# First attention of a four-stage block: rows and queries of batches 0 and 1 made in the set-up, between value products in four banks

## The diff under test

The steps xt, xs, q0, q1 and qs and the moves qw, k0, qr and k1 become functions (make_query, round_query, split_query, move_queries) with unchanged bodies, which both the set-up and the slots call. The set-up calls them for batches 0 and 1: TensorE transposes the rows ahead of value products 0 and 6 and makes the queries ahead of value products 3 and 9; VectorE and ScalarE have matching places. Value products rotate over four banks instead of two. Batch 0's moves and the loads of the first feed-forward weights are issued in the set-up's SyncE queue, and the rows of batch 2 are loaded and normalised there. On GpSimd the first ln_inverse comes ahead of the clearing of the values, and three bias additions now stand at the head of its queue in the pipeline. Slots -3 and -2 are gone.

```diff
@@ -235,6 +346,8 @@
             KJ = [(i, c, n0, n) for i, (n0, n) in enumerate(KN) for c in range(C)]
             k_banks = [T0, T1, MX, PV, O0, O1]
             NKB = len(k_banks)
+            v_banks = [S0, S1, O0, O1]
+            QUERY_AT = [0, 6]
 
             W_PARTS = [slice(inner, 2 * inner), slice(2 * inner, 3 * inner), slice(0, inner)]
             w_of = {part: [kv[:, :, n * inner:(n + 1) * inner] if n < 2 else w[:] for n in range(3)]
@@ -261,12 +374,22 @@
                 sp.dma_start(bqk[:, 1, :], bk).then_inc(small_in, 16)
                 sp.dma_start(bv_all[:], bv).then_inc(small_in, 16)
                 load(sp, 1, 1)
+                sp.wait_ge(x_loaded[0], 16)
+                load(sp, 2, 0)
 
                 sp.wait_ge(k_cleared, 2)
                 for part, (keys, ready) in enumerate(((k_hi, k_rounded), (k_lo, k_done))):
                     sp.wait_ge(ready, len(KJ))
                     sp.dma_start(keys_dram[part].rearrange("b r c s -> r b (c s)"),
                                  keys[:].bitcast(F32).rearrange("r b c s -> r b (c s)")).then_inc(kb_stored, 16)
+                for what in ("qw", "k0", "qr", "k1"):
+                    move_queries(sp, what, 0, 0)
+                sp.wait_ge(kb_stored, 32)
+                for n, w in enumerate(("w_gate", "w_up")):
+                    sp.dma_start(fw[:, n * FW:(n + 1) * FW].rearrange("p (f d) -> p f d", d=D),
+                                 ffn[w].rearrange("(f p) d -> p f d", p=P)).then_inc(fw_in, 16)
+                sp.dma_start(fw[:, 2 * FW:3 * FW].rearrange("p (o f) -> p o f", o=DC),
+                             ffn["w_down"].rearrange("(o p) f -> p o f", p=P)).then_inc(fw_in, 16)
 
             @block.gpsimd
             def _(pool):
@@ -279,11 +402,13 @@
                 pool.memset(pick[:].bitcast(F32), 0.0).then_inc(cleared, 1)
                 pool.memset(kb[:].bitcast(F32), 0.0).then_inc(cleared, 1)
                 pool.memset(mt[:].bitcast(F32), 0.0).then_inc(cleared, 1)
+                ln_inverse(pool, 0)
                 pool.memset(values[:], 0.0).then_inc(v_cleared, 1)
                 pool.wait_ge(v_cleared, 1)
 
                 pool.memset(values[:, :, :, d:DV], 1.0).then_inc(v_cleared, 1)
-                ln_inverse(pool, 0)
+                ln_inverse(pool, 1)
+                ln_inverse(pool, 2)
 
             @block.scalar
             def _(act):
@@ -301,12 +426,16 @@
                 act.activation(tg[:], gate_raw[:], ACT.Tanh).then_inc(g_done, 1)
                 act.wait_ge(cleared, 1)
                 act.activation(pick[0:HEADS, :, :], pick_raw[:], ACT.Copy).then_inc(picked, 1)
+                ln_normalise(act, 0)
                 for n, (_, c, n0, nn) in enumerate(KJ):
                     act.wait_ge(k_sum, n + 1)
                     act.activation(k_hi[:, n0 // S:(n0 + nn) // S, c, 0:S],
                                    k_banks[n % NKB][:, 0:nn].rearrange("p (b s) -> p b s", s=S), ACT.Identity,
                                    bias=bqk[:, 1, c:c + 1]).then_inc(k_rounded, 1)
-                ln_normalise(act, 0)
+                for b in range(2):
+                    round_query(act, "xt", b, b)
+                    ln_normalise(act, b + 1)
+                    round_query(act, "q1", b, b)
 
                 act.activation(warm[:], gate_raw[:], ACT.Exp)
 
@@ -336,8 +465,13 @@
                         op1=ALU.subtract).then_inc(k_done, 1)
                 dve.wait_ge(v_cleared, 2)
                 for b in range(B):
+                    if b in QUERY_AT:
+                        split_query(dve, "xs", QUERY_AT.index(b), QUERY_AT.index(b))
+                        ln_moments(dve, QUERY_AT.index(b) + 1, (QUERY_AT.index(b) + 1) % 2)
+                    if b - 3 in QUERY_AT:
+                        split_query(dve, "qs", QUERY_AT.index(b - 3), QUERY_AT.index(b - 3))
                     dve.wait_ge(v_sum, b + 1)
-                    src = (S0, S1)[b % 2][0:S, 0:inner].rearrange("p (h v) -> p h v", h=HEADS)
+                    src = v_banks[b % 4][0:S, 0:inner].rearrange("p (h v) -> p h v", h=HEADS)
                     dve.tensor_tensor(values[0:S, b, :, 0:d], src,
                                       bv_all[0:S, :].rearrange("p (h v) -> p h v", h=HEADS),
                                       ALU.add).then_inc(v_done, 1)
@@ -357,21 +491,25 @@
                                             kc == 0, kc == DC - 1)
                     last.then_inc(k_sum, 1)
 
-                pe.wait_ge(w_split, 2)
+                pe.wait_ge(w_split, len(W_PARTS))
                 for b in range(B):
-                    if b >= 2:
-                        pe.wait_ge(v_done, b - 1)
+                    if b in QUERY_AT:
+                        pe.wait_ge(k_done, 1)
+                        make_query(pe, "xt", QUERY_AT.index(b))
+                    if b - 3 in QUERY_AT:
+                        make_query(pe, "q0", QUERY_AT.index(b - 3))
+                        make_query(pe, "q1", QUERY_AT.index(b - 3))
+                    if b >= 4:
+                        pe.wait_ge(v_done, b - 3)
+                    elif b >= 2:
+                        pe.wait_ge(k_done, b + 3)
                     for kc in range(DC):
-                        last = three_passes(nc, (S0, S1)[b % 2][0:S, 0:inner],
+                        last = three_passes(nc, v_banks[b % 4][0:S, 0:inner],
                                             c_hi[:, kc, b * S:(b + 1) * S], c_lo[:, kc, b * S:(b + 1) * S],
                                             kv_hi[:, kc, inner:2 * inner], kv_lo[:, kc, inner:2 * inner],
                                             kc == 0, kc == DC - 1)
                     last.then_inc(v_sum, 1)
 
-        xt_hi = sb("xt_hi", [P, DC, T], F32R)
-        xt_lo = sb("xt_lo", [P, DC, T], F32R)
-        q_hi = sb("q_hi", [P, 2, C, T], F32R)
-        q_lo = sb("q_lo", [P, 2, C, T], F32R)
         maxima = sb("maxima", [P, TT, HEADS])
         prob = sb("prob", [P, 4, 2, T])
         vb = sb("vb", [P, 2, HEADS, PITCH])
...
@@ -469,8 +598,6 @@
                         step(what, b, par)
 
 
-            slot(-3, 1, ahead=False, front=False, middle=False, back=False, end=False)
-            slot(-2, 0, front=False, middle=False, back=False, end=False)
             slot(-1, 1, middle=False, back=False, end=False)
             slot(0, 0, back=False, end=False)
             slot(1, 1, end=False)
...
+                elif what in AHEAD:
+                    move_queries(sp, what, b, par)
...
-            add_bias(pool, 0)
+            for b in range(3):
+                add_bias(pool, b)
             slots(pool, POOL_SLOT, step, POOL_EARLY)
```

More of the change, by code:

```diff
@@ L209, in add_bias @@
             last.then_inc(biased, 1)
+        xt_hi = sb("xt_hi", [P, DC, T], F32R)
+        xt_lo = sb("xt_lo", [P, DC, T], F32R)
+        q_hi = sb("q_hi", [P, 2, C, T], F32R)
+        q_lo = sb("q_lo", [P, 2, C, T], F32R)
+        xt_ready, xt_rounded, xt_split = sem("xt_ready"), sem("xt_rounded"), sem("xt_split")
+        q_ready, q_rounded, q_split = sem("q_ready"), sem("q_rounded"), sem("q_split")
+        q_moved, kb_moved, vb_moved = ([sem(f"{x}{par}") for par in range(2)] for x in ("q_moved", "kb_moved", "vb_moved"))
@@ new lines, in stacked_attention, with wait_turn @@
+        sp_passed, scores, fw_in = sem("sp_passed"), sem("scores"), sem("fw_in")
+        q_stored = [sem("q_stored0"), sem("q_stored1")]
+        Q_MOVES, K_MOVES = 2, 6
+        ffn = env["ffn_weights"]
+        FW = HID0 * D // P
+        fw = keys_then_fw[:, 0:3 * FW]
+        def wait_turn(eng, moved, each, b, par):
+            if isinstance(b, int):
+                eng.wait_ge(moved[par], (b // 2 + 1) * each)
+            else:
+                eng.wait_ge(moved[par], (b - par) * (each // 2) + each)
@@ new lines, in move_queries @@
+        def move_queries(sp, what, b, par):
+            if what in ("k0", "k1"):
+                a = int(what[1])
+                if a == 0 and isinstance(b, int) and b == 0:
+                    sp.wait_ge(kb_stored, 32)
+                    sp.wait_ge(cleared, 3)
+                if not (isinstance(b, int) and b < 2):
+                    sp.wait_ge(scores, (b - 2) * PAIRS + PAIRS // 2 * (a + 1))
+                    sp.sem_inc(sp_passed, 1)
+                for group in range(3):
+                    rows = slice(32 * group + d * a, 32 * group + d * (a + 1))
+                    src = keys_dram[group // 2, bass.ds(b, 1), a * P // 2:(a + 1) * P // 2, :, :]
+                    sp.dma_start(kb[rows, par, a, :, :].bitcast(F32).rearrange("r p s -> r (p s)"),
+                                 src.rearrange("o (r j) c s -> r (o j c s)", j=J)).then_inc(kb_moved[par], 16)
+            elif what == "qw":
+                sp.wait_ge(q_split, b + 1)
+                sp.sem_inc(sp_passed, 1)
+                if not (isinstance(b, int) and b < 2):
+                    wait_turn(sp, q_moved, 16 * Q_MOVES, b - 2, par)
+                for part, q in enumerate((q_hi, q_lo)):
```

(86 more changed lines are left out.)

## The computation

```python
def _L0_xattn_ref(x, context, Wq, bq, Wk, bk, Wv, bv, Wo, bo):
    q = x @ Wq.T + bq
    k = context @ Wk.T + bk
    v = context @ Wv.T + bv
    ...  # 16 heads of depth 16
    scores = jnp.einsum('bhtd,bhcd->bhtc', q, k) / jnp.sqrt(jnp.asarray(d, x.dtype))
    attn = jax.nn.softmax(scores, axis=-1)
    out = jnp.einsum('bhtc,bhcd->bhtd', attn, v)
    ...
    return out @ Wo.T + bo

x = x + jnp.tanh(g_xattn[0]) * _L0_xattn_ref(_layernorm(x, axis=-1), ctx_1024, ...)
x = x + jnp.tanh(g_ffn[0]) * _L0_ffn_ref(_layernorm(x, axis=-1), ...)
x = x + jnp.tanh(g_xattn[1]) * _L1_xattn_ref(_layernorm(x, axis=-1), ctx_1024, ...)
x = x + jnp.tanh(g_ffn[1]) * _L1_ffn_ref(_layernorm(x, axis=-1), ...)
```

## Baseline

| what | value |
| --- | --- |
| median of 3 runs | 1094.6 us (1093.14 to 1094.95) |
| profiled execution, its own time | 1098.77 us |
| span of the profiled execution | 1097.0 us |
| mean granted TensorE clock | 0.919 of full speed |
| TensorE (PE) busy | 935.3 us, 85% |
| VectorE (DVE) busy | 784.8 us, 72% |
| ScalarE (ACT) busy | 616.9 us, 56% |
| GpSimd (POOL) busy | 245.0 us, 22% |

### Profiler output for the unedited kernel

The page is one execution under the profiler, slowest core; times in us unless marked ns, Lnnn a source line. Parts: engine busy times, 40 slices in busy tenths (PEclk is TensorE's granted clock), DMA queues, the critical chain, the costliest instruction groups (busy, mean ns, idle before and its releaser), DMA issues. The chain is left out here.

```text
span 1097.0 us, 20133 instructions
## 1 busy us (share of the span) xinstructions
PE 935.3 (85%) x6641; PEld 828.3 (76%) x6641; DVE 784.8 (72%) x1580; ACT 616.9 (56%) x1063; POOL 245.0 (22%) x436
## 2 busy tenths in 40 slices
PE   6589999999289998700699975999999998999998
PEld 5468888887168876500589964999999987998888
DVE  5358888876348889979889733777777768766671
ACT  4157777766167689969667434566666543222230
POOL 4223333321299000000022210111111104111210
PEclk9689999999679999955699986999999988999999
DMA  6845555541323167688222566755655510001001
GB/s 188 235 126 146 144 144 144 145 126 40 114 79 154 77 190 242 222 274 282 94 85 104 167 179 145 170 123 124 124 122 124 116 39 1 20 21 35 23 19 39
DMA packets 100356, 135.69 MB, mean 124 GB/s; under 512 B 42678, under 2 KB 76470, under 8 KB 97606
## 3 DMA queue, kind: packets, MB, share of 16 engines
q1 hardware_dynamic: 99382, 132.61, 42.9%
q10 hardware_dynamic: 608, 1.18, 0.5%
q0 software_dynamic: 304, 1.10, 0.3%
HBM read 69.73 MB, written 45.82 MB: 105 GB/s over the span
## 5 line engine op out<-in xcount | busy, mean ns | idle before, releaser
L2654 ACT ACTIVATE f_h<-bank,f_b 128x512 f32<-128x512 f32 x64 | 43.4, 691 | 112.9 <-PE bank L43 65.1
L41 PE MATMUL bank<-f_xt_hi,f_w_all 128*128 128x512 f32 x192 | 79.0, 412 | 9.7 <-DMA f_xt_lo<-x_spill 7.7
L685 DVE TENSOR_REDUCE a_maxima<-bank 128x4 f32<-128x308 f32 x128 | 60.3, 471 | 29.2 <-PE bank L769 27.8
L610 ACT ACTIVATE a_prob<-bank 77x512 f32<-77x512 f32 x128 | 72.3, 589 | 11.3 <-PE bank L794 10.9
L42 PE MATMUL bank<-f_xt_lo,f_w_all 128*128 128x512 f32 x192 | 77.4, 403 | 0.0
L43 PE MATMUL bank<-f_xt_hi,f_w_all 128*128 128x512 f32 x192 | 77.1, 402 | 0.0
L43 PE MATMUL bank<-f_w_hi,f_h_lo 128*128 128x256 f32 x256 | 72.4, 283 | 0.0
L42 PE MATMUL bank<-f_w_lo,f_h_hi 128*128 128x256 f32 x256 | 72.3, 282 | 0.0
L41 PE MATMUL bank<-f_w_hi,f_h_hi 128*128 128x256 f32 x256 | 72.0, 281 | 0.0
L791 PE MATMUL bank<-a_stack,a_kb 96*77 96x256 f32 x256 | 70.7, 300 | 0.6 <-ACT a_mt L603 0.5
L41 PE MATMUL bank<-f_d_hi,f_w_all 128*128 128x256 f32 (+1 forms) x224 | 64.6, 288 | 5.3 <-DVE f_w_all L2187 3.8
(11 more groups left out here) (317 smaller groups left out, 3129.1 us busy)
## 6 DMA issues: line engine op xcount, KB each, us to landing
u_spill<-f_ubuf SPq DMA_DIRECT2D x48, 256.0 KB, 2.4
f_w_all<-u_spill SPq DMA_DIRECT2D x24, 512.0 KB, 4.6
a_stack<-a_queries SPq DMA_DIRECT2D x16, 512.0 KB, 4.8
a_q_max<-a_q_hi SPq DMA_DIRECT2D x30, 256.0 KB, 4.4
a_kb<-a_key_spill SPq DMA_DIRECT2D x96, 77.0 KB, 2.6
xres<-in_x SPq DMA_DIRECT2D x16, 256.0 KB, 4.2
a_queries<-a_q_hi SPq DMA_DIRECT2D x16, 256.0 KB, 3.5
a_queries<-a_q_lo SPq DMA_DIRECT2D x16, 256.0 KB, 3.8
```

The source lines that it names most:

```text
L41: nc.tensor.matmul(out, w_hi, m_hi, start=start, stop=False)
L610: act.activation(prob[0:S, n % 4, :, :].rearrange("p a b -> p (a b)"), (S0, S1)[n % 2][0:S, :], ACT.Exp, scale=SCALE).then_inc(probs, 1)
L685: dve.tensor_reduce(maxima[:, t, 4 * k:4 * k + 4], MX[:, 0:4 * SE].rearrange("p (h s) -> p h s", s=SE)[:, :, 0:S], AX.X, ALU.max).then_inc ...
L2654: act.activation(h[:, n % 2, :], hbank[n % 4][:, :], ACT.Gelu, bias=b1[:, n:n + 1]).then_inc(h_ready, 1)
```

## Expected

Latency, not any engine, was taken as the bound: set-up ends 9.7 us later, near 41.7, yet maxima start near 43.3 instead of 49.75; 6.4 us gained less 0.4 gives 1088.6 us, range 1085.6 to 1092.2.

## Measured

Change in run time: -0.43%.

The changed kernel took 1091.17 us (median of 20 runs, 1085.74 to 1095.64), the kernel before 1095.74 us in the same comparison (20 runs): a ratio of 0.9957, 95% interval 0.9942 to 0.9971, so 3.2 to 6.4 us faster and most likely 4.6 to 4.7. The profiled execution took 1090.48 us, that of the kernel before 1098.77, which is 3 us above its median.

The account below looks back on a forecast made before the run.

Parts of the forecast that it names:

- gain of 6.0 us: Whole kernel: 6.4 us gained at the first maxima product, less 0.4 for bias additions queued on GpSimd.
- The clearing as first cost: Set-up: the 6.94 us clearing of the values moves behind the first rows' statistics, ends near 23.7; xs only then.
- The chain of the two queries: Set-up: xs to end of qs takes 6.0 us per query; batch 0's ready near 29.8, batch 1's at 37.3.
- VectorE evicts nothing while it waits for a query: Set-up: after the second query three value products to make and four to evict, at 0.70 pitch, ending near 40.2.
- batch 0's queries and keys would hold nothing: Before the first maxima: batch 0's queries, stored from about 30, arrive near 40 and delay nothing.
- The clock in the set-up: Set-up: about 1.5 us added for value products at TensorE's lower clock, so the set-up ends near 41.7.
- What is given back behind the set-up: Behind the set-up: 0.4 us of the gain lost to bias additions queued on GpSimd.
- case for slower: 1.2 GHz from 30 us, set-up ending near 46, weights delaying batch 3's statistics and maxima: 1097 us; slower given 0.04.
- Later slots are full and should shift whole: Slots behind the lead-in: they start earlier by the gain and keep their lengths.

## Afterwards

### Why the prediction was right, and where a step missed

**Main cause of the outcome.** The kernel before made the queries of batches 0 and 1 in the open, one after the other, each 7.46 us from transpose to transpose, with TensorE busy for 3.6 of them. The change puts both chains under value products that TensorE had to make anyway. The set-up grew by 8.1 us (last eviction ending at 40.15 instead of 32.02), the two slots that went had taken 14.9, and the rows' transposes and the wait for keys in front of the first maxima product shrank from 2.5 us to 0.6, so that product came 8.55 us earlier (41.20 instead of 49.75). With only one of the two queries in the set-up it came 2.8 us earlier and the time was 0.21% below the kernel before; with only the four banks it came 0.7 earlier, and the time was the same within 0.25%. So it is the hidden latency, of both queries.

The forecast took its gain of 6.0 us from 1094.6, the median of three runs. Over twenty runs the kernel before took 1095.74, so of the 2.6 us between the forecast 1088.6 and the measured 1091.17, 1.1 lies in that starting value and 1.4 in the gain.

**The clearing as first cost: right.** The forecast had the clearing of the values end near 23.7 us (its terms add up to 23.5) and hold VectorE's first split until then. It ended at 23.47, and the split began at 23.50. With VectorE's wait for it moved behind the split (and the gate-scaled bias, which would have run into the clearing, moved too) the split began at 21.49 and the set-up ended 1.9 us sooner.

**The chain of the two queries: right.** Forecast 29.8 and 37.3 us for their ends, measured 29.52 and 36.97. The forecast took the 6.0 us from split to query over from the kernel before without saying what fills them. It is the statistics and the normalisation of the next batch's rows, behind which ScalarE rounds the query; that path was moved along unchanged, and so was its length, though the second query's own products took 1.6 us at the full clock instead of 2.9. TensorE had ended them at 33.84, and ScalarE began to round that query at 35.24. Rounding ahead of the normalisation could therefore save up to 1.4 us there (an estimate from these two times; no run tried it). That VectorE evicts nothing while it waits for a query also held: after the second query it evicted five values back to back, with two more to come. That batch 0's queries and keys would hold nothing held too, but narrowly: with the set-up 1.9 us shorter the first maxima product waited 1.23 us for keys.

**The clock in the set-up: mis-sized.** The sum had 1.5 us for value products at the lower clock and a set-up end of 41.7. It ended at 40.15; without that term the sum gives 40.2. TensorE did fall to 1.2 GHz, from 25.4 to 28.6 us, but at that time the products ran in the shadow of the query chain and cost nothing; from 30 to 40 us the granted clock was 1.00. With 1.05 us from set-up to first maxima product instead of 1.5, that product came at 41.20 where 43.3 was forecast.

**What is given back behind the set-up: mis-sized the other way, 0.4 forecast and 2.9 measured.** The 0.4 was meant for bias additions on GpSimd, which ended at 44.58 and held nothing; what was there in fact is a load, and the clock. The 2.25 MB of feed-forward weights are now issued 2.0 us ahead of batch 3's 256 KB of rows, instead of 11.9, and VectorE stood 1.98 us in the middle of the maxima for these rows. The forecast had this wait, but only in its case for slower. With those rows loaded ahead of the weights the hole between two maxima products shrank from 3.52 to 1.45 us, and the first attention ended 1.7 us earlier in that trace. The page "DMA: Bandwidth & Descriptors" of the Trainium skill says under "Issuing engines are not separate DMA queues" that DMAs run on the same 16 engines and interleave, regardless of the engine that started them. Here SyncE issued both, so no run tests the last part; that the loads share what moves them agrees with the trace, in which the DMA engines' mean busy share was 0.95 from 40 to 50 us and the rows took 7.4 us from issue to landing, against a median of 4.3 for all row loads.

The rest is clock. Slots 0 and 1 took 29.2 us instead of 26.8 with the same 218 TensorE instructions, at a granted clock of 0.86 instead of 1.00: TensorE was still at 1.2 GHz for the first 4.5 us of slot 0, and fell to it again for some 3 us in slot 1. Where the clock was 1.00 in these slots, with VectorE's wait and the bias moved, they took 27.0. Why the clock was lower here was not isolated. The hole alone does not decide it: that run had one of 3.20 us and a clock of 1.00, while the run with the rows ahead of the weights had none and 0.94. Behind slot 1 the lead was down to 4.54 us; by the end of the first attention it was 5.66, so some of this came back later. How much of the loss belongs to the change and how much to these two executions is open: with only the four banks the lead grew from 0.97 us before slot 0 to 2.11 at the end of the first attention, in code that is the same in both.

**The two misses nearly cancel.** The first maxima product came 2.1 us earlier than forecast and 2.5 us more was given back behind it. That is why 5.66 us were left at the end of the first attention, near the forecast 6.0, and a measured 4.6 (3.2 to 6.4) in the whole; that closeness is in part luck. "Later slots are full and should shift whole" failed for slots 0 and 1, which took 2.4 us more, and held from the fourth batch on: the shift stayed between 4.9 and 5.9 us to the end of that stage.

### What to carry to other kernels

A lead-in that is a chain between engines can be hidden under products that are independent of it, and its price is read as the delay of the last of them, not as the sum of the work moved. When a transfer moves to another place in a queue, look at what now stands behind it: a small load that the next step needs goes ahead of large ones that nobody awaits. When a long GpSimd operation moves, see which VectorE operations it now runs beside. When a chain has the same length at two clocks, ask which engine's queue sets it.

### What the runs showed of the hardware

- A VectorE tensor_scalar of 128x256 f32, SBUF to SBUF, took 7.08 us when it began 0.01 us after a 6.94 us GpSimd memset, and 0.35 to 0.37 us in the other traces; the wait shows as busy time of the instruction, not as idle time before it. The trace agrees with "SBUF — State Buffer" of the Trainium skill, "Who interferes with whom", by which a VectorE operation in a two-port mode and a GpSimd operation exclude each other for the whole instruction, and tensor_scalar can enter such a mode. Beside the same memset the scalar_tensor_tensor from PSUM (3.41 us for six), a tensor_tensor with one input in PSUM (0.68) and bn_stats (0.74 for two) ran at their usual lengths. In the changed kernel's own trace the bias ended 0.06 us before the memset began.
- SyncE's issuing of transfers counts towards the end of a block that all engines leave together: with one query in the set-up VectorE's last eviction ended at 37.19 us, SyncE issued the last weight load until 38.18, and TensorE, idle for 2.04 us, began the next slot at 38.78.
- Executions of one kernel vary by more than this change gains: the 20 of the changed kernel lie between 1085.74 and 1095.64 us. From the last sigmoid of the second stage (461.93 and 461.97 us) to the end of the span, two traces with the same code there differ by 3.6 us. The 8.3 us between the two profiled spans is for that reason not the gain; 5.66 of it lies in the part that was changed.
